# A lookup's comparisons and the gated additions move from VectorE to GpSimd

## The chip, the cores and the metric

The kernel runs on one core of a Trainium2 chip. The metric is the time of one execution on the device in microseconds. Engines are named as in the profile: PE is TensorE (PEld its weight loads), DVE is VectorE, ACT is ScalarE, POOL is GpSimd, SP is SyncE, which here issues the transfers.

## The reference

Two transformer layers on x of shape (4, 512, 512), each with a modulated normalisation before, and a gated sum after, each of its two parts:

```python
h = _layernorm(x, axis=-1) * (1 + ca) + sa
x = x + ga * _L0_attn_ref(h, ...)[0]     # 32 query heads, 8 key heads of 64, RoPE, causal
h = _layernorm(x, axis=-1) * (1 + cb) + sb
x = x + gb * _L0_ffn_ref(h, ...)         # causal attention, 16 heads of 32
...                                      # layer 1: ca, sa, ... from its own modulation
x = x + ga * _L1_attn_ref(h, ...)        # attention above the diagonal, 16 heads of 32
h = _layernorm(x, axis=-1) * (1 + cb) + sb
x = x + gb * _L1_ffn_ref(h, lut, gate_idx, up_idx, down_idx)
```

The last part is a gated MLP whose weights are looked up: `w = lut[idx]`, with 16 values in `lut` and three index arrays of 1376 x 512.

## The kernel before

**Stages.** After a short start come 16 GQA iterations (four chunks of heads for each of four batches) of 32 steps, then 8 batches of 64 steps of the attention with 16 heads (four of layer 0, "lower", four of layer 1, "upper"), then the MLP. All steps of the first two stages are one loop, `for step in steps`, that each engine runs with its own list of work; what stands in a step, and in which order, is written out by hand, and semaphores do the rest. Each engine works its instructions off in order.

**The ring of a unit.** One step deals with one unit: 128 query rows of one head, with 1 to 4 blocks of 128 keys. PE makes the scores of units s and s + 1 in the even step s (`pe_scores`). DVE takes the negated row maximum of unit s in step s (`dve_max`, L287). ACT forms the exponential and its sum (`act_exp`, L334). DVE takes the reciprocal of the sums of units s - 2 and s - 1 in the even step s (`dve_reciprocal`, L300). POOL scales the unit by it (`pool_norm`, L347) at its step s, for which it has to wait for DVE's step s + 2. PE transposes unit s - 4 in step s (`pe_turn`, L249), and DVE or ACT evicts it. The scores have three banks, so PE's scores of a unit wait for the exponential three units before.

**The lookup.** The 32 index pieces (128 x 528) are turned into weights under the first two stages, one piece for each GQA iteration and two for each batch, one for each half of its 64 steps. For a piece, ACT converts the indices to bf16 (`idb`), then come 16 terms: `eq = (idb == k)` into one of two buffers (L631), and `acc = eq * lut[k] + acc` (L648; the first term is L645). In the kernel before DVE does both, and it makes the comparison of the next term ahead of each product (`dve_compare` in `dve_terms`). A term may overwrite a buffer of `eq` when the term two before has been added (`s_acc`). After the 16th term ACT takes the high part and DVE the low part, and SP stores the piece.

**The gated sums.** When PE has a tile of an output projection, DVE multiplies it with the gate (`dve_gate`, L380), adds it into x a step later (`dve_add`, L385), and a step after that takes the statistics for the next normalisation (`dve_stats`). There are four such tiles in a GQA iteration, in a batch (in its first half) and in an MLP batch, 112 in all; the 16 of the MLP are dealt with in its own loop.

**POOL** has the normalisations, in the GQA iterations two additions of RoPE (`qn`, L1177, and twice `kn`, L1182, at odd steps 3 to 17, ahead of the normalisation of that step), and the powers of the layer norms.

Of the kernel before, what the change touches and what calls it, by code (L numbers as in the profile page):

```python
# [22 lines left out]
ALU = mybir.AluOpType  # L23
# [6 lines left out]
TT = S // P  # L30
# [20 lines left out]
def at(it, per, n):  # L51

    return n if it is None else it * per + n
# [296 lines left out]
class Gated:  # L350
# [21 lines left out]
    def dve_gate(self, dve, r, t, bank):  # L372
# [6 lines left out]
            dve.wait_ge(self.s_x, n - 1)  # L379
        dve.tensor_tensor(self.tmp[:, t % 2, :], bank[:, :], self.gate[:, :], ALU.mult).then_inc(self.s_tmp, 1)  # L380

    def dve_add(self, dve, r, t):
        n = r * TT + t
        dve.wait_ge(self.s_tmp, n + 1)
        dve.tensor_tensor(self.x[:, t, :], self.x[:, t, :], self.tmp[:, t % 2, :], ALU.add).then_inc(self.s_x, 1)  # L385
# [202 lines left out]
class Lookup:  # L588
# [35 lines left out]
        act.wait_ge(self.s_acc, at(job, self.NLUT, self.NLUT))  # L624
        act.activation(self.w[:, 0, :], self.acc, ACT.Copy).then_inc(self.s_hi, 1)

    def dve_compare(self, dve, job, k):
        if k >= 2:

            dve.wait_ge(self.s_acc, at(job, self.NLUT, k - 1))  # L630
        dve.tensor_scalar(self.eq[:, k % 2, :], self.idb[:, :], float(k), None, ALU.is_equal).then_inc(self.s_eq, 1)  # L631

    def dve_terms(self, dve, job, count):

        for _ in range(count):
            k = self.n
            if k == 0:
                dve.wait_ge(self.s_idb, at(job, 1, 1))
                self.dve_compare(dve, job, 0)
            if k + 1 < self.NLUT:  # L640
                self.dve_compare(dve, job, k + 1)
            dve.wait_ge(self.s_eq, at(job, self.NLUT, k + 1))
            e = self.eq[:, k % 2, :]
            if k == 0:
                dve.tensor_scalar(self.acc, e, self.lut[:, 0:1], None, ALU.mult).then_inc(self.s_acc, 1)  # L645
            else:
                dve.wait_ge(self.s_acc, at(job, self.NLUT, k))
                dve.scalar_tensor_tensor(out=self.acc, in0=e, scalar=self.lut[:, k:k + 1], in1=self.acc,  # L648
                                         op0=ALU.mult, op1=ALU.add).then_inc(self.s_acc, 1)
            self.n += 1  # L650
# [19 lines left out]
def build_layers(nc, c, bank, consts, layers, x_in, w, rec_srcs, mha_srcs, lookup, w_cols, h_gqa, h_heads, h_mlp, x_dram, out, gate_row, next_norm):  # L670
# [14 lines left out]
    ITS = NCH * B  # L685
# [6 lines left out]
    NB = 2 * B  # L692
# [10 lines left out]
    at = lambda name, offset, shape, dt=F32: c.at(name, base + offset, shape, dt)  # L703
# [65 lines left out]
    res = Gated(c)  # L769
    lk = Lookup(c, *lookup, 0, idb, eq, lut_w)  # L770
# [63 lines left out]
    ADD_Q_AT, ADD_K_AT = (3, 7, 11, 15), (5, 9, 13, 17)  # L834
    G_VAR_AT, G_POW_AT, G_RSTD_AT, G_XN_AT = 3, 3, 5, 6
    G_SHIFT_AT, G_SPLIT_AT = (12, 14, 16, 18), (13, 15, 17, 19)
    G_TERMS_AT = (7, 9, 11, 13, 15, 17, 18, 18, 19, 22, 22, 23, 26, 26, 27, 27)
    G_CONVERT_AT, G_HI_AT, G_LO_AT = 5, 29, 30
    QKV_AT, WO_AT = 18, 1
    LAST = ITS - B  # L840
    VECTORS_AT, SQRT_AT, SCALE_AT = 1, 2, 4

    gates = {}
# [21 lines left out]
    PARTS = MSTEPS // len(JOBS)  # L865
    AHEAD = JOBS.index(("q", 0))
    GATE_AT = PARTS * (JOBS.index(("o", 0)) + 1)
# [4 lines left out]
    PIECES = 2  # L872
    LUT_STEPS = MSTEPS // PIECES
    CONVERT_AT, HI_AT, LO_AT = 2, 27, 28
    TERMS_AT = [4 + k * 7 // 5 for k in range(lk.NLUT)]
    O_SPLIT_AT = 26
    NEXT_Q, NEXT_K, NEXT_V, NEXT_O = 8, 15, 24, 26
    NEXT_AT = {(B - 1, NEXT_Q + k): k for k in range(KT)}
# [32 lines left out]
    def gqa_at(t):  # L911

        return divmod(t, STEPS) if t < GQA + G_SPLIT_AT[-1] + 1 else (None, None)
# [12 lines left out]
    def first_of(q):  # L926

        first.x = first.xn = xs[q]
        first.hh = h[:, :, :, :].rearrange("p z k s -> p k z s") if q == 0 else hh
        first.banks = bank[2:6] if q < 2 else [bank[6], bank[7]] * 2  # L930
        return q
# [21 lines left out]
    with nc.Block() as block:  # L953
# [188 lines left out]
        @block.gpsimd  # L1142
        def _(pool):
            _, ident_b, mask_lower, mask_upper, last_col, row_fix = consts
            pool.memset(ident[:, :], 0.0).then_inc(s_zero, 1)
            pool.memset(s_sil[:, :, :, :], 0.0).then_inc(s_zero, 1)
            pool.memset(ident_b[:, :], 0.0).then_inc(s_zero, 1)
            pool.memset(mask_lower[:, :], 0.0).then_inc(s_zero, 1)
            pool.memset(mask_upper[:, :], 0.0).then_inc(s_zero, 1)
            pool.memset(last_col[:, :], 0.0).then_inc(s_zero, 1)  # L1150
            pool.memset(row_fix[:, :], 1.0).then_inc(s_zero, 1)
            pool.wait_ge(s_zero, 7)
            for t in (ident, ident_b):
                pool.affine_select(out=t[:, :], in_=t[:, :], compare_op=ALU.not_equal, fill=1.0, base=0,
                                   pattern=[[-1, P]], channel_multiplier=1).then_inc(s_const, 1)

            pool.affine_select(out=mask_lower[:, :], in_=mask_lower[:, :], compare_op=ALU.is_ge, fill=NEG, base=0,
                               pattern=[[-1, P]], channel_multiplier=1).then_inc(s_const, 1)

            pool.affine_select(out=mask_upper[:, :], in_=mask_upper[:, :], compare_op=ALU.is_ge, fill=NEG, base=-1,  # L1160
                               pattern=[[1, P]], channel_multiplier=-1).then_inc(s_const, 1)
            pool.memset(last_col[:, P - 1:P], 1.0 / S).then_inc(s_const, 1)

            pool.affine_select(out=row_fix[:, :], in_=row_fix[:, :], compare_op=ALU.is_ge, fill=float(TT), base=P - 2,
                               pattern=[[0, 1]], channel_multiplier=-1).then_inc(s_const, 1)
            norm.pool_start(pool)
            first.pool_start(pool)
            first.pool(pool, first_of(0))
            first.pool(pool, first_of(1))
            for step in steps:  # L1170
                it, s = gqa_at(step)
                if it is not None:
                    i = target(it, "q")
                    if i is not None and s in ADD_Q_AT:
                        t = ADD_Q_AT.index(s)
                        pool.wait_ge(s_rq, TT * i + t + 1)
                        pool.tensor_tensor(qn[:, t, :], qn[:, t, :], rn[:, t % 2, 0:QC], ALU.add).then_inc(s_qadd, 1)  # L1177
                    if i is not None and s in ADD_K_AT:
                        t = ADD_K_AT.index(s)
                        pool.wait_ge(s_rkv, TT * i + t + 1)  # L1180
                        for d in (1, 0):
                            pool.tensor_tensor(kn[:, t, :, d, :], kn[:, t, :, 0, :],  # L1182
                                               rn[:, t % 2, QC:].rearrange("p (g e) -> p g e", e=HD), ALU.add).then_inc(s_kadd, 1)
                    nrm, q = norm_job(it)
                    if nrm is not None and s == G_POW_AT:
                        nrm.pool(pool, q)
                it, s = heads_at(step)
                if it is not None and s == POW_AT:
                    norm.pool(pool, B - 1 + it)
                u = fl.unit_at(step)  # L1190
                if u is not None:
                    fl.pool_norm(pool, u)

        @block.scalar
        def _(act):
# [181 lines left out]
        def _(dve):  # L1377
# [102 lines left out]
            for step in steps:  # L1480
                gi, gs = gqa_at(step)
                it, s = heads_at(step)
                if step in gates:
                    r, t = gates[step]
                    res.dve_gate(dve, r, t, bank[6])
                if it is not None:
                    n, z = divmod(s - GATE_AT, PARTS)
# [12 lines left out]
                if g is not None:  # L1500
# [1 line left out]

                        dve.wait_ge(first.s_t, KT * B)
                    fl.dve_lo(dve, g, output_of(g))
                if step - 1 in gates:
                    res.dve_add(dve, *gates[step - 1])
                if step - 2 in gates and gates[step - 2][0] >= LAST:
                    r, t = gates[step - 2]
                    dve.wait_ge(res.s_x, r * TT + t + 1)
                    norm.dve_stats(dve, t)  # L1510
                if gi is not None:
                    i = target(gi, "q")
                    if i is not None and gs in ROPE_Q_AT:
                        t = ROPE_Q_AT.index(gs)
                        n = TT * i + t
# [8 lines left out]
                    if i is not None and gs in ROPE_KV_AT:  # L1524
                        t = ROPE_KV_AT.index(gs)
                        n = TT * i + t
# [24 lines left out]
                    if 0 <= gi < ITS:  # L1551
                        lk.dve_terms(dve, gi, G_TERMS_AT.count(gs))
                        if gs == G_LO_AT:
                            lk.dve_lo(dve, gi)
                    if gi == ITS - 1:
                        if gs == VECTORS_AT:
                            rec.dve_vectors(dve)
                        k, z = divmod(gs - SCALE_AT, 4)
# [8 lines left out]
                if it is not None:  # L1567
                    r, q = ITS - 1 + it, norm_of(B - 1 + it)
                    n, z = divmod(s - GATE_AT, PARTS)
                    if 0 <= n < TT and z == 1:  # L1570
                        res.dve_add(dve, r, n)
                    if 0 <= n < TT and z == 2:
                        dve.wait_ge(res.s_x, r * TT + n + 1)
                        norm.dve_stats(dve, n)
                    if s == VAR_AT:
# [24 lines left out]
                    if it < NB:  # L1600
                        piece, z = divmod(s, LUT_STEPS)
                        if z in TERMS_AT:
                            lk.dve_terms(dve, ITS + it * PIECES + piece, 1)
# [6 lines left out]
            for c in range(F_FILL, MLP + F_LAG):  # L1610
# [7 lines left out]
                b, n = divmod(c - F_LAG, NC_)  # L1618
                if c >= F_LAG and n == NC_ - 1:
                    r = LAST_R + 1 + b  # L1620
# [552 lines left out]
```

## Time and profile before

| | |
|---|---|
| median of 3 runs | 2529.25 us (2528.59 to 2532.76) |
| profiled execution | 2529.65 us, its span 2527.6 us |
| mean granted clock of PE, share of full speed | 0.975 |
| busy share of the span | PE 95%, DVE 70%, ACT 48%, POOL 34% |

Busy shares are means over stages with different limits. Times in the views are microseconds from the span's start, and a view of idle time names the engine whose result ended it.

### The profile page before, as it was taken

What the parts mean: (1) busy time and instruction counts of PE and PEld (TensorE: products, weight loads), DVE (VectorE), ACT (ScalarE), POOL (GpSimd) and SP (SyncE); (2) the same over time, 40 slices, a digit from 0 to 9 for tenths busy, and PEclk for the clock granted to TensorE, in tenths of its full rate; (3) what the DMA queues carried; (4) which work ended last, traced back from release to release, by engine and by line L of the source; (5) the groups of instructions that cost most, each with busy time, mean ns of one, the idle gap of its engine ahead of it and who ended that gap; (6) DMA issues with size and microseconds to landing.
All of it is one profiled execution on the core that took longest, in us unless ns stands there. A gap on an engine that the chain in (4) does not pass through costs nothing. (4 is left out here: it accounts for less than half of the span.)

```text
span 2527.6 us, 43160 instructions
## 1 busy us (share of the span) xinstructions
PE 2398.3 (95%) x13984; PEld 1629.2 (64%) x13984; DVE 1764.0 (70%) x4221; ACT 1213.7 (48%) x3463; POOL 846.9 (34%) x1251
## 2 busy tenths in 40 slices
PE   5899999999999999988899999999999999999996
PEld 3556666666666666654666666666666665888885
DVE  5777878888788878879387877868787877312222
ACT  2355544554454444444356657675665656211111
POOL 2333444444444444332144444443433434000000
PEclk8999999999999999997999999999999999999998
DMA  9234221312232221222222122322212142702100
GB/s 345 98 109 110 101 85 64 106 65 94 85 110 85 101 81 58 81 89 80 101 97 101 56 76 92 119 68 80 101 48 85 65 177 82 278 34 71 38 18 37
DMA packets 101613, 238.34 MB, mean 94 GB/s; under 512 B 19688, under 2 KB 23784, under 8 KB 96784
## 3 DMA queue, kind: packets, MB, share of 16 engines
q1 hardware_dynamic: 101392, 235.60, 26.3%
q8 instruction: 114, 1.87, 0.3%
q14 instruction: 107, 0.88, 0.1%
HBM read 155.28 MB, written 80.30 MB: 93 GB/s over the span
## 5 line engine op out<-in xcount | busy, mean ns | idle before, releaser
L347 POOL TENSOR_SCALAR lay_w<-lay_w,lay_rs 128x128 f32<-128x128 f32 (+3 forms) x1024 | 692.1, 684 | 1225.2 <-DVE lay_rs L300 1224.3
L334 ACT ACTIVATE lay_w<-bank,lay_nmax 128x128 f32<-128x128 f32 (+3 forms) x1024 | 541.8, 529 | 784.1 <-DVE lay_nmax L287 764.6
L287 DVE TENSOR_REDUCE lay_nmax<-bank 128x1 f32<-128x128 f32 (+3 forms) x1024 | 492.6, 482 | 343.4 <-PE bank L237 340.0
L249 PE MATMUL bank<-all_ident,lay_w 128*128 128x128 f32 x2560 | 459.2, 279 | 21.5 <-ACT lay_pt L317 9.8
L648 DVE SCALAR_TENSOR_TENSOR lay_lut_w<-lay_eq,lay_lut,lay_lut_w 128x528 f32<-128x528 bf16 x480 | 415.7, 866 | 1.7
L249 PEld LDWEIGHTS bank<-all_ident,lay_w 128*128 128x128 f32 x2560 | 306.0, 143 | 74.7 <-issue 28.3
L317 ACT ACTIVATE lay_pt<-bank 128x128 f32<-128x128 f32 (+3 forms) x768 | 319.8, 416 | 67.3 <-PE bank L249 66.0
L233 PE MATMUL bank<-lay_kt,lay_qt 64*128 64x128 f32 (+3 forms) x1024 | 259.1, 492 | 16.3 <-ACT lay_w L334 15.4
L1655 PE MATMUL bank<-lay_f_h,lay_f_w 128*128 128x512 f32 (+1 forms) x1056 | 253.9, 393 | 0.0
L233 PE MATMUL bank<-lay_m_kt,lay_m_qt 32*128 32x256 f32 (+3 forms) x1024 | 236.6, 485 | 6.0 <-ACT lay_w L334 5.6
L1655 PEld LDWEIGHTS bank<-lay_f_h,lay_f_w 128*128 128x128 f32 (+1 forms) x1056 | 195.0, 186 | 43.3 <-issue 0.6
L1655 PE MATMUL bank<-lay_m_h,lay_m_wqkv 128*128 128x512 f32 x768 | 212.3, 411 | 7.6 <-issue 7.6
L1655 PE MATMUL bank<-lay_wo,lay_ot 128*128 128x512 f32 x768 | 209.0, 412 | 0.0
L1655 PE MATMUL bank<-lay_wq,lay_h 128*128 128x512 f32 x768 | 198.8, 409 | 10.5 <-DVE lay_h L545 7.0
L334 ACT ACTIVATION_READ_ACCUMULATOR lay_w<-bank,lay_nmax 128x1 f32 x1024 | 203.4, 199 | 0.0
L1409 DVE TENSOR_TENSOR lay_f_hh<-lay_f_act,lay_f_hh 128x512 fp32r<-128x512 f32 (+1 forms) x44 | 30.4, 692 | 242.0 <-ACT lay_f_hh L1275 242.0
L631 DVE TENSOR_SCALAR lay_eq<-lay_idb 128x528 bf16<-128x528 bf16 x512 | 176.6, 350 | 1.8
L233 PEld LDWEIGHTS bank<-lay_kt,lay_qt 64*128 64x128 f32 x1024 | 97.2, 188 | 115.8 <-issue 68.1
L1655 PEld LDWEIGHTS bank<-lay_wq,lay_h 128*128 128x128 f32 x768 | 144.0, 195 | 40.8 <-issue 8.7
L272 PE MATMUL bank<-lay_pt,lay_v 128*64 128x512 f32 (+3 forms) x1024 | 168.6, 451 | 0.0
L319 DVE COPY lay_pt<-bank 128x512 f32<-128x512 f32 (+1 forms) x256 | 140.2, 548 | 31.6 <-PE bank L249 27.8
L1655 PEld LDWEIGHTS bank<-lay_m_h,lay_m_wqkv 128*128 128x128 f32 x768 | 136.4, 191 | 30.8 <-issue 7.8
(157 smaller groups left out, 2952.7 us busy)
## 6 DMA issues: line engine op xcount, KB each, us to landing
h_work<-lay_hh SPq DMA_DIRECT2D x60, 512.0 KB, 3.0
lay_h<-h_work SPq DMA_DIRECT2D x15, 2048.0 KB, 7.8
x_work<-lay_x SPq DMA_DIRECT2D x24, 1024.0 KB, 4.7
lay_x<-x_work SPq DMA_DIRECT2D x24, 1024.0 KB, 6.0
w_work<-lay_lut_w SPq DMA_DIRECT2D x32, 528.0 KB, 3.1
lay_f_w<-w_work SPq DMA_DIRECT2D x11, 1536.0 KB, 12.0
lay_m_h<-h_work SPq DMA_DIRECT2D x8, 2048.0 KB, 7.9
lay_lut_w<-in_idx_dram SPq DMA_DIRECT2D x32, 264.0 KB, 2.8
```

Source lines behind the costliest of these rows:

```text
L233: pe.matmul(self.scores(v)[:, 0:n * P], q(h)[rows, i * P:(i + 1) * P], k(h)[rows, k0 * P:(k0 + n) * P], start=True, stop=False)
L249: mm = pe.transpose(self.bank[self.TURNED[u % len(self.TURNED)]][:, to * P:(to + 1) * P], self.w[:, u % self.WR, m * P:(m + 1) * P], self. ...
L272: mm = pe.matmul(self.bank[self.VALUES][a * hd:(a + 1) * hd, c0:c1], v(h, j), self.pt[:, o:o + c1 - c0], start=(m == 0), stop=(lower and m ...
L287: dve.tensor_reduce(self.nmax[:, u % self.SMALL:u % self.SMALL + 1], self.scores(u)[:, 0:n * P], AX, ALU.max, negate=True).then_inc(self.s ...
L317: eng.activation(dst, src, ACT.Copy).then_inc(self.s_pt_act, 1)
L319: eng.tensor_copy(dst, src).then_inc(self.s_pt_dve, 1)
L334: act.activation(self.w[:, u % self.WR, 0:n * P], self.scores(u)[:, 0:n * P], ACT.Exp, bias=self.nmax[:, k:k + 1], accum_out=self.sums[:, ...
L347: pool.tensor_scalar(w, w, self.rs[:, k:k + 1], 1.0, ALU.mult, ALU.mult).then_inc(self.s_norm, 1)
L631: dve.tensor_scalar(self.eq[:, k % 2, :], self.idb[:, :], float(k), None, ALU.is_equal).then_inc(self.s_eq, 1)
L648: dve.scalar_tensor_tensor(out=self.acc, in0=e, scalar=self.lut[:, k:k + 1], in1=self.acc, op0=ALU.mult, op1=ALU.add).then_inc(self.s_acc, 1)
L1409: dve.tensor_tensor(f_hh[0:r, c % 2, 1, :], f_act[0:r, c % F_ACTS, :], f_hh[0:r, c % 2, 0, :].bitcast(F32), ALU.subtract).then_inc(s_flo, 1)
L1655: mm = pe.matmul(out, lhs(a), rhs(e), start=(k == 0 and z == 0), stop=(k == KT - 1 and z == 2))
```

## The change

POOL makes the 512 comparisons (`pool_compare`) and 96 of the 112 additions into x (`pool_add`); those of the MLP stay on DVE. Both stand at the end of POOL's step, behind its normalisation. The terms on DVE have no comparison of their own any more and wait for `s_eq`. The terms' steps are spread (`G_TERMS_AT`) or moved by one (`TERMS_AT`); the comparison of a term at step s is issued at POOL's step s - 1 for an even s and s - 2 for an odd one (`G_EQ_AT`, `EQ_AT`). So the odd steps 9, 13, 17, 21 and 25 of a GQA iteration hold two comparisons each, and 5, 11, 15 and 19 of a half batch. The additions are issued at steps 19, 23, 27 and 31 of a GQA iteration and 11, 15, 19 and 23 of a batch, behind the comparisons of the same step; the statistics follow one step later than before.

```diff
+    def pool_add(self, pool, r, t):
+        n = r * TT + t
+        pool.wait_ge(self.s_tmp, n + 1)
+        pool.tensor_tensor(self.x[:, t, :], self.x[:, t, :], self.tmp[:, t % 2, :], ALU.add).then_inc(self.s_x, 1)
...
-    def dve_compare(self, dve, job, k):
+    def pool_compare(self, pool, job, k):
+        if k == 0:
+            pool.wait_ge(self.s_idb, at(job, 1, 1))
         if k >= 2:
-            dve.wait_ge(self.s_acc, at(job, self.NLUT, k - 1))
-        dve.tensor_scalar(self.eq[:, k % 2, :], self.idb[:, :], float(k), None, ALU.is_equal).then_inc(self.s_eq, 1)
+            pool.wait_ge(self.s_acc, at(job, self.NLUT, k - 1))
+        pool.tensor_scalar(self.eq[:, k % 2, :], self.idb[:, :], float(k), None, ALU.is_equal).then_inc(self.s_eq, 1)
     def dve_terms(self, dve, job, count):
         for _ in range(count):
             k = self.n
-            if k == 0:
-                dve.wait_ge(self.s_idb, at(job, 1, 1))
-                self.dve_compare(dve, job, 0)
-            if k + 1 < self.NLUT:
-                self.dve_compare(dve, job, k + 1)
             dve.wait_ge(self.s_eq, at(job, self.NLUT, k + 1))
...
-    G_TERMS_AT = (7, 9, 11, 13, 15, 17, 18, 18, 19, 22, 22, 23, 26, 26, 27, 27)
+    G_TERMS_AT = (7, 9, 10, 11, 13, 14, 15, 17, 18, 19, 21, 22, 23, 25, 26, 27)
+    G_EQ_AT = [2 * (s // 2) - 1 for s in G_TERMS_AT]
...
-    TERMS_AT = [4 + k * 7 // 5 for k in range(lk.NLUT)]
+    TERMS_AT = [5 + k * 7 // 5 for k in range(lk.NLUT)]
+    EQ_AT = [2 * (s // 2) - 1 for s in TERMS_AT]
...
                 u = fl.unit_at(step)
                 if u is not None:
                     fl.pool_norm(pool, u)
+                if gi is not None and 0 <= gi < ITS:
+                    for k, at_step in enumerate(G_EQ_AT):
+                        if at_step == gs:
+                            lk.pool_compare(pool, gi, k)
+                if it is not None and it < NB:
+                    piece, z = divmod(s, LUT_STEPS)
+                    for k, at_step in enumerate(EQ_AT):
+                        if at_step == z:
+                            lk.pool_compare(pool, ITS + it * PIECES + piece, k)
+                if step + 1 in gates:
+                    res.pool_add(pool, *gates[step + 1])
+                if it is not None:
+                    n, z = divmod(s + 1 - GATE_AT, PARTS)
+                    if 0 <= n < TT and z == 0:
+                        res.pool_add(pool, ITS - 1 + it, n)
...
-                if step - 1 in gates:
-                    res.dve_add(dve, *gates[step - 1])
-                if step - 2 in gates and gates[step - 2][0] >= LAST:
-                    r, t = gates[step - 2]
+                if step - 3 in gates and gates[step - 3][0] >= LAST:
+                    r, t = gates[step - 3]
...
-                    if 0 <= n < TT and z == 1:
-                        res.dve_add(dve, r, n)
-                    if 0 <= n < TT and z == 2:
+                    if 0 <= n < TT and z == 3:
                         dve.wait_ge(res.s_x, r * TT + n + 1)
                         norm.dve_stats(dve, n)
```

## Rows read from the trace of the kernel before

**Rows 1.** The page's first part: busy us, share of the span, instructions

```profile
PE 2398.3 (95%) x13984; PEld 1629.2 (64%) x13984; DVE 1764.0 (70%) x4221; ACT 1213.7 (48%) x3463; POOL 846.9 (34%) x1251
```

**Rows 2.** Busy time by stretch; the three last numbers: PE's clock, DMA, GB/s

```profile
364.50:432.10 67.60, 66.89 (x411) 45.04 (x410) 54.41 (x129) 32.27 (x100) 28.72 (x44) 1.00 0.22 79
...
1123.90:1250.10 126.20, 102.75 (x457) 65.32 (x455) 76.65 (x192) 49.88 (x127) 26.92 (x36) 0.84 0.31 106
...
1472.60:1527.90 55.30, 54.33 (x343) 34.80 (x342) 43.58 (x113) 31.02 (x97) 24.38 (x33) 1.00 0.21 74
1527.90:1581.30 53.40, 53.11 (x349) 34.68 (x349) 39.84 (x100) 38.25 (x110) 23.05 (x32) 1.00 0.22 79
```

**Rows 3.** POOL in order of time: start, us, line, operation; merged rows have a count

```profile
383.00 1.34 POOL L1177 TENSOR_TENSOR lay_qn<-lay_qn,lay_rn 128x512 f32<-128x512 f32 x1
...
399.30 0.69 POOL L347 TENSOR_SCALAR lay_w<-lay_w,lay_rs 128x512 f32<-128x512 f32 x1 [1.30 <-DVE lay_rs L300]
...
1473.26 1.36 POOL L347 TENSOR_SCALAR lay_w<-lay_w,lay_rs 128x512 f32<-128x512 f32 x2 [0.93 <-DVE lay_rs L300]
...
1484.42 1.70 POOL L347 TENSOR_SCALAR lay_w<-lay_w,lay_rs 128x384 f32<-128x384 f32 x2 [3.35 <-DVE lay_rs L300]
...
1490.58 0.72 POOL L347 TENSOR_SCALAR lay_w<-lay_w,lay_rs 128x128 f32<-128x128 f32 x2 [1.16 <-DVE lay_rs L300]
```

**Rows 4.** PE in order of time, two transposes

```profile
400.32 0.61 PE L249 MATMUL bank<-all_ident,lay_w 128*128 128x128 f32 x4
...
1493.32 0.28 PE L249 MATMUL bank<-all_ident,lay_w 128*128 128x128 f32 x1
```

**Rows 5.** DVE's groups: count, busy us, mean ns, idle before and what ended it

```profile
L287 DVE TENSOR_REDUCE lay_nmax<-bank 128x1 f32<-128x128 f32 (+3 forms) x1024 | 492.6, 482 | 343.4 <-PE bank L237 340.0
L648 DVE SCALAR_TENSOR_TENSOR lay_lut_w<-lay_eq,lay_lut,lay_lut_w 128x528 f32<-128x528 bf16 x480 | 415.7, 866 | 1.7
L631 DVE TENSOR_SCALAR lay_eq<-lay_idb 128x528 bf16<-128x528 bf16 x512 | 176.6, 350 | 1.8
...
L385 DVE TENSOR_TENSOR lay_x<-lay_x,lay_tmp 128x512 f32<-128x512 f32 x112 | 82.9, 741 | 0.7
...
L380 DVE TENSOR_TENSOR lay_tmp<-bank,lay_gate 128x512 f32<-128x512 f32 x112 | 76.4, 682 | 21.1 <-PE bank L1655 15.3 <-issue 3.7 <-PE bank L665 2.1
```

**Rows 6.** POOL's groups, shapes apart

```profile
L347 POOL TENSOR_SCALAR lay_w<-lay_w,lay_rs 128x128 f32<-128x128 f32 x256 | 110.5, 441 | 249.1 <-DVE lay_rs L300 248.3
L1177 POOL TENSOR_TENSOR lay_qn<-lay_qn,lay_rn 128x512 f32<-128x512 f32 x64 | 85.5, 1335 | 11.3 <-DVE lay_rn L1390 11.3
L1182 POOL TENSOR_TENSOR lay_kn<-lay_kn,lay_rn 128x128 f32<-128x128 f32 x128 | 56.4, 462 | 11.0 <-DVE lay_v L1532 11.0
```

**Rows 7.** DVE in order of time

```profile
381.99 0.15 DVE L300 RECIPROCAL lay_rs<-lay_sums 128x2 f32<-128x2 f32 x1
...
383.11 1.79 DVE L648 SCALAR_TENSOR_TENSOR lay_lut_w<-lay_eq,lay_lut,lay_lut_w 128x528 f32<-128x528 bf16 x1
...
425.43 0.15 DVE L300 RECIPROCAL lay_rs<-lay_sums 128x2 f32<-128x2 f32 x1
...
1484.06 0.15 DVE L300 RECIPROCAL lay_rs<-lay_sums 128x2 f32<-128x2 f32 x1
...
1484.46 0.29 DVE L631 TENSOR_SCALAR lay_eq<-lay_idb 128x528 bf16<-128x528 bf16 x1
...
1487.39 0.77 DVE L648 SCALAR_TENSOR_TENSOR lay_lut_w<-lay_eq,lay_lut,lay_lut_w 128x528 f32<-128x528 bf16 x1
1488.07 0.28 DVE L287 TENSOR_REDUCE lay_nmax<-bank 128x1 f32<-128x128 f32 x1
...
1522.43 0.15 DVE L300 RECIPROCAL lay_rs<-lay_sums 128x2 f32<-128x2 f32 x1
...
1538.83 0.15 DVE L300 RECIPROCAL lay_rs<-lay_sums 128x2 f32<-128x2 f32 x1
...
1576.55 0.15 DVE L300 RECIPROCAL lay_rs<-lay_sums 128x2 f32<-128x2 f32 x1
```

More of the change, by code:

```diff
@@ L1170, in _ @@
             for step in steps:
-                it, s = gqa_at(step)
+                gi, gs = it, s = gqa_at(step)
                 if it is not None:
```

## The prediction

> **What bounds the kernel now.** I read the page's busy line first, then the busy time by stretch, the instruction groups of DVE and POOL, and last the order of time around the lookup. The reader is to see that PE sets the pace: it is busy 95% of the span [rows 1], and one GQA iteration away from the ends has 66.89 us of PE work in 67.60 us, one half of a lower batch of the second stage 54.33 of 55.30 or 53.11 of 53.40 [rows 2]. In the stretches that hold the lookup there is about 1 us in 60 to win. DVE in the same stretches is busy 54.41, 43.58 and 39.84 us, so a lighter DVE shortens nothing unless it is DVE that PE waits for.
>
> What can be lost is larger, because everything hangs in one ring: scores (PE), row maximum (DVE), exponential (ACT), reciprocal of the sums (DVE, once for two units, two steps later), normalisation (POOL), and the transpose (PE, four steps after the scores). How much a late reciprocal may cost is the gap between the end of a normalisation and the transpose that takes it. In the GQA iteration one unit is normalised at 399.30 + 0.69 = 399.99 and transposed at 400.32, 0.33 us later [rows 3, 4]; in the second stage one of a pair that takes 0.72 us from 1490.58 is ready at 1490.94 and transposed at 1493.32, 2.4 us later [rows 3, 4]. I use the middle, 1.3 us, as what a stretch can lose before PE stands.
>
> **What moves.** 512 comparisons leave DVE (176.6 us) and 96 of the 112 additions into x (0.741 us each, 71 us) [rows 5]. On POOL an addition of this shape is the q addition's, 1335 ns [rows 6], so 128 us. The trace has no comparison on POOL. Its nearest row is the normalisation, also one tensor input and one output: 1.36 us for two of 128x512, 0.68 each [rows 3]; with 16 more columns I take 0.70. The lower bound is the 441 ns of the 128x128 group, the upper one the 1335 ns of the addition with two tensor inputs [rows 6]. POOL then holds 847 + 512 x 0.70 + 128 = 1333 us, half the span: not full. No table is loaded and no DMA is added. SP's store of x now waits for POOL's last addition at step 31, where it waited for DVE's at step 33 of the same count, and the next use of x is at step 20 of the following iteration, so that costs nothing.
>
> The Trainium skill (GPSIMD Engine Reference, section 3.1) gives 1.8 cycles per element as the best loop, 769 ns measured for 512 elements. By that figure the comparison would take an estimated 0.79 us and the sum below would grow by an estimated 0.09 x 15 x 30 = 41 us; the trace's 0.68 us for 512 columns decides here.
>
> **The new wait.** POOL runs its queue in order. The comparison for a term of an even step s stands at POOL's step s - 1, behind the normalisation of unit s - 1, and that one waits for the reciprocal which DVE gives in step s. DVE then ends its own step s by waiting for that comparison. Queued behind this wait on DVE are the maximum of step s + 1, the evictions, and the next reciprocal; ACT's exponential waits for the maximum, POOL's next normalisation for the reciprocal, PE for both. So DVE, which made the comparison itself in 350 ns [rows 5], now waits for a whole round through POOL. The terms of odd steps are asked for one step earlier, and their round is mostly covered by the odd step's own maximum.
>
> POOL and DVE also exclude each other: a product-and-add of DVE that started at 383.11 beside POOL's addition (383.00, 1.34 us) took 1.79 us, where an undisturbed one takes 0.77 and lets the next start after 0.68 [rows 3, 7]. It therefore also stands behind whatever POOL has started next: the second comparison where two are issued together, or the addition into x.
>
> The Trainium skill (SBUF - State Buffer, section Who interferes with whom) says that the port pair of the two engines is held for the whole instruction by whoever starts first, when DVE reads two SBUF inputs. By that rule this blocking applies to every pair here; the 1.79 us agree. Without the rule and the row the sum would be the 2670 us given under the rivals.
>
> **The sum, by the round of a pair of steps**, from one reciprocal to the next. Reciprocal to first normalisation 0.36 (1484.06 to 1484.42 [rows 3, 7]); two normalisations 1.04 (the mean of 0.72 and 1.36 [rows 3]); comparison 0.70; product-and-add 0.68; maximum 0.40 (482 ns less the 0.08 by which rows overlap [rows 5]); reciprocal 0.07, by the same overlap.
> - Terms in both steps of the pair: 0.36 + 1.04 + 0.70 + 0.70 (behind the second comparison) + 0.68 + 0.40 + 0.68 + 0.40 + 0.07 = 5.03 us.
> - A term in the even step alone: 0.36 + 1.04 + 0.70 + 0.68 + 0.40 + 0.40 + 0.07 = 3.65 us.
> - A term in the odd step alone: 0.36 + 1.04 + 0.70 + 0.68 + 0.40 + 0.07 = 3.25 us.
>
> *GQA iteration*, ten pairs, steps 8 to 26: five with two terms (10, 14, 18, 22, 26) 25.15, five with an odd term 16.25. POOL's k additions fall into three of the first kind, 3 x 0.92 (two of 462 ns each [rows 6]), its q additions into three of the second, 3 x 1.34; two products stand behind an addition into x, 2 x 1.34. On DVE three gates and three evictions lie in the round, 6 x 0.6 (682 ns less the overlap [rows 5]). Together 25.15 + 16.25 + 2.76 + 4.02 + 2.68 + 3.60 = 54.5 us. Before, these ten pairs took 425.43 - 381.99 = 43.44 [rows 7]. Less 1.3: 9.7 us.
>
> *Second half of a batch*, eleven pairs, steps 6 to 26 of the half: four with two terms 20.12, four even 14.60, three odd 9.75, and 2.2 of three evictions and two splits in odd steps (estimates of 0.33 and 0.6, by their sizes, from the gate's row): 46.7. Before: 1576.55 - 1538.83 = 37.72 [rows 7]. Less 1.3: 7.7 us.
>
> *First half*: the same 44.5, 1.0 of evictions, four gates 2.4, two statistics 1.2 (as the gate), and four products behind an addition into x, of whose 1.34 about 1.0 each lies in the round: 53.1. Before: 1522.43 - 1484.06 = 38.37 [rows 7]. Less 1.3: 13.4 us.
>
> PE has nothing to catch up with afterwards (about 1 us per stretch), so these add. I count 14 of the 16 GQA iterations, since the last has 23 us of idle PE already [rows 2] and the first also waits elsewhere: 14 x 9.7 + 8 x (13.4 + 7.7) = 305 us. Upper batches are taken as lower ones. The profiled execution took 2529.65 us (span 2527.6 and 2.05 around it; the median is 2529.25, 0.4 below), so 2529.65 + 305 = **2834 us**.
>
> **How far it may be off.** A comparison of 1.34 us adds 0.64 x 15 x 30 = 288 (15 comparisons in the round of each of 30 stretches): 3122. One of 0.44 takes off 117: 2717. Without the exclusion a pair with two terms loses 0.70 and the products behind additions lose their wait: 3.5 per GQA iteration, 6.6 and 4.8 per half, 14 x 3.5 + 8 x 11.4 = 140: 2670. With a comparison of 0.44 besides, some 80 less: about 2590. PE's clock works the other way: where PE stood often, in the last GQA iteration, 1.2 GHz was granted for part of the time (share 0.84, against 1.00 in the full stretches [rows 2]); 3% of the 2000 us concerned would be 60, part of it under the new waits.
>
> **Rivals.**
> 1. *Faster: the wait falls into idle DVE time.* DVE loses 248 us of work, and its lateness is what PE waits for in places. For it: DVE has 13.2 us idle in a GQA iteration [rows 2], and in steps 10 and 14 a rope stands between reciprocal and term. Against: PE's idle time is all there is to win, 0.7 x 14 + 8 x (1.0 + 0.3) = 20 us; half of it gives 2520. It decides if POOL's round (2.1 us and more) ends before DVE comes to the term, that is if DVE has 2 us of its own work there; at step 6 of a first half it came to the comparison 0.40 us after the reciprocal (1484.06 and 1484.46 [rows 7]). Chance 0.07.
> 2. *No difference*: the round eats all slack but no more. 0.03, 2530.
> 3. *Hidden but for the first halves*: only the additions hurt, 8 x 6.6 = 53: 2582. 0.04.
> 4. *The comparison costs like an addition*: 3122, above 3020. For it: nothing but the missing row. 0.06.
> 5. *POOL itself is full*: with 45 us of work in 67.6 it isn't.
>
> **How the numbers follow.** The round through POOL has 0.80. Its own range runs from 2620, between the sum without exclusion and that with the cheap comparison too, to 3020, two thirds of the way to the dear comparison or some clock lost besides. Below lie cases 1 to 3 (0.14), above it case 4 (0.06), so this range is also the one given. Slower by more than 0.2% (about what a measurement here can tell from no change): 0.80 + 0.04 + 0.06 = 0.90; within 0.2%: 0.03; faster: 0.07.
>
> **What the profile would show.** The waits list has DVE's product (the second line of the lookup's term) waiting for POOL's lay_eq, 1 to 2 us each in even steps, some 200 to 400 us in all; it isn't in the list now. POOL's comparison group has 512 instructions of about 0.7 us, DVE is busy about 1520 us, POOL about 1330, PE as before but 85% of the span. A GQA iteration takes 77 us, the two halves of a batch about 69 and 61. PE's transposes wait for POOL's lay_w. I am wrong if DVE's new waits end with PE's stretches unchanged (rival 1), or if the comparison's group is far from 0.7 us.

## The result: slower by 27%, beyond the range

The changed kernel takes 3211.01 us (median of 4 runs, 3200.92 to 3212.68) against 2531.01 for the kernel before, timed beside it: ratio 1.2682 [1.2665, 1.2699]. The direction was forecast, the size was not: 2834 was predicted, and 3211 lies above the range.

The profile after (its own time 3212.68, span 3210.6, mean granted clock 0.877). First the page's busy line, to set against [rows 1]:

```profile
PE 2746.0 (86%) x13984; PEld 1809.4 (56%) x13984; DVE 1616.1 (50%) x3613; ACT 1213.2 (38%) x3463; POOL 1690.2 (53%) x1859
```

PE's 95% has become 86%, DVE is idle half the time, and POOL has twice its work, 1690 us where 1333 was predicted. The stretches of [rows 2] after the change, same columns: one GQA iteration, the first and the second half of a lower batch, then the whole GQA stage and the whole second stage (each from the first row maximum to the one that begins the next stretch):

```profile
433.60:521.30 87.70, 76.03 (x411) 49.99 (x410) 46.85 (x110) 32.12 (x100) 57.03 (x64) 0.90 0.17 61
1867.90:1950.95 83.05, 70.29 (x339) 42.29 (x338) 42.21 (x92) 30.76 (x96) 49.21 (x53) 0.82 0.13 48
1950.95:2027.07 76.12, 66.74 (x355) 40.75 (x354) 36.01 (x84) 38.57 (x110) 43.84 (x48) 0.87 0.15 53
...
83.60:1545.40 1461.80, 1238.40 (x6531) 814.35 (x6532) 823.68 (x1894) 561.71 (x1681) 919.82 (x1013) 0.88 0.20 70
1545.40:2823.20 1277.80, 1087.09 (x5522) 663.91 (x5520) 652.29 (x1460) 568.34 (x1646) 748.45 (x804) 0.84 0.17 62
```

67.60, 55.30 and 53.40 us have become 87.70, 83.05 and 76.12. Each grew by 20 to 28 us, the other iterations and halves by 13 us and more, and no engine is busy throughout, so time went into waiting. The same 411 matmuls of a GQA iteration hold PE for 76.03 us in place of 66.89. A lower granted clock, 0.90 there and no longer 1.00, is a part of that. Another is that fewer of them run side by side: the 64 matmuls of the scores (L233) have a mean of 530 ns in place of 482, 10% more, but hold PE for 18.1 us in place of 14.9, 21% more.

The groups of the operations that moved, with those of DVE's product and the normalisation (count, busy us, mean ns, idle before and its releaser), to set against [rows 5, 6]:

```profile
L638 POOL TENSOR_SCALAR lay_eq<-lay_idb 128x528 bf16<-128x528 bf16 x512 | 850.4, 1663 | 32.3
L347 POOL TENSOR_SCALAR lay_w<-lay_w,lay_rs 128x128 f32<-128x128 f32 (+3 forms) x1024 | 568.9, 564 | 1031.0 <-DVE lay_rs L300 1031.0
L650 DVE SCALAR_TENSOR_TENSOR lay_lut_w<-lay_eq,lay_lut,lay_lut_w 128x528 f32<-128x528 bf16 x480 | 450.3, 938 | 873.1 <-POOL lay_eq L638 869.5 <-DVE lay_hh L550 3.4
...
L385 POOL TENSOR_TENSOR lay_x<-lay_x,lay_tmp 128x512 f32<-128x512 f32 x96 | 122.8, 1280 | 27.0 <-DVE lay_tmp L380 22.0
```

A comparison takes 1663 ns on POOL, where 700 was forecast and DVE took 350. DVE's product has 873 us of idle time in front of it, nearly all for POOL's comparison; before it had 1.7. The list of waits (engine, line and what it waited for: us, times, longest):

```profile
ACT lay_w L334 <- DVE lay_nmax L287: 1482.6, 724, 7.9
POOL lay_w L347 <- DVE lay_rs L300: 1031.0, 508, 21.1
DVE lay_lut_w L650 <- POOL lay_eq L638: 869.5, 430, 3.6
...
PEld bank L233 <- ACT lay_w L334: 204.1, 239, 7.5
```

One round of a pair of steps, POOL and then DVE in order of time:

```profile
466.96 1.53 POOL L638 TENSOR_SCALAR lay_eq<-lay_idb 128x528 bf16<-128x528 bf16 x1
470.18 0.59 POOL L347 TENSOR_SCALAR lay_w<-lay_w,lay_rs 128x384 f32<-128x384 f32 x1 [1.68 <-DVE lay_rs L300]
470.73 0.87 POOL L1186 TENSOR_TENSOR lay_kn<-lay_kn,lay_rn 128x128 f32<-128x128 f32 x2
471.58 0.58 POOL L347 TENSOR_SCALAR lay_w<-lay_w,lay_rs 128x384 f32<-128x384 f32 x1
472.25 3.72 POOL L638 TENSOR_SCALAR lay_eq<-lay_idb 128x528 bf16<-128x528 bf16 x2
```

```profile
469.82 0.15 DVE L300 RECIPROCAL lay_rs<-lay_sums 128x2 f32<-128x2 f32 x1
...
473.82 0.77 DVE L650 SCALAR_TENSOR_TENSOR lay_lut_w<-lay_eq,lay_lut,lay_lut_w 128x528 f32<-128x528 bf16 x1 [2.59 <-POOL lay_eq L638]
474.50 0.68 DVE L287 TENSOR_REDUCE lay_nmax<-bank 128x1 f32<-128x512 f32 x1
476.00 0.77 DVE L650 SCALAR_TENSOR_TENSOR lay_lut_w<-lay_eq,lay_lut,lay_lut_w 128x528 f32<-128x528 bf16 x1 [0.82 <-POOL lay_eq L638]
476.69 0.28 DVE L287 TENSOR_REDUCE lay_nmax<-bank 128x1 f32<-128x128 f32 x1
476.89 0.15 DVE L300 RECIPROCAL lay_rs<-lay_sums 128x2 f32<-128x2 f32 x1
```

The reader sees the ring closed: the reciprocal (469.82) lets POOL normalise (470.18), behind both normalisations and the k additions come two comparisons (472.25), DVE stands 2.59 us for the first and 0.82 for the second, and only then come the maximum and the next reciprocal (476.89), for which POOL stands. DVE and POOL wait for each other in turn, and this round takes 7.07 us.

### The profile page after: what moved, and what is told of

Read it like the earlier page. It is cut to its first block, busy times and chain, and to the rows that moved or that the text cites. A ratio compares the mean times of both kernels' runs of the same rounds, so it can differ in the third digit from the quotient of the medians.

```text
span 3210.6 us, 43147 instructions
## 1 busy us (share of the span) xinstructions
PE 2746.0 (86%) x13984; PEld 1809.4 (56%) x13984; DVE 1616.1 (50%) x3613; ACT 1213.2 (38%) x3463; POOL 1690.2 (53%) x1859
## 4 chain that ended last, share of the span: by engine, by line
PE 36%; POOL 34%; issue 14%; DVE 13%; ACT 1%; DMA 1%; POOLq 0%; SPq 0%; DVEq 0%; ACTq 0%
POOL lay_eq L638 21%; PE bank L1670 18%; POOL lay_w L347 9%; PE bank L233 6%; DVE lay_lut_w L650 5%; PE bank L667 4%; PE bank L272 3%; PE bank L249 3%; DVE lay_nmax L287 3%; POOL lay_qn L1181 2%; DVE lay_rs L300 2%; POOL lay_kn L1186 2%; PE bank L237 1%; DVE lay_pt L319 1%; DVE lay_tmp L380 1%
## 5 line engine op out<-in xcount | busy, mean ns | idle before, releaser
L347 POOL TENSOR_SCALAR lay_w<-lay_w,lay_rs 128x128 f32<-128x128 f32 (+3 forms) x1024 | 568.9, 564 | 1031.0 <-DVE lay_rs L300 1031.0
L650 DVE SCALAR_TENSOR_TENSOR lay_lut_w<-lay_eq,lay_lut,lay_lut_w 128x528 f32<-128x528 bf16 x480 | 450.3, 938 | 873.1 <-POOL lay_eq L638 869.5
L638 POOL TENSOR_SCALAR lay_eq<-lay_idb 128x528 bf16<-128x528 bf16 x512 | 850.4, 1663 | 32.3
L249 PE MATMUL bank<-all_ident,lay_w 128*128 128x128 f32 x2560 | 519.2, 307 | 247.4 <-ACT lay_pt L317 177.2
L249 PEld LDWEIGHTS bank<-all_ident,lay_w 128*128 128x128 f32 x2560 | 339.9, 159 | 332.1 <-issue 300.1
L233 PE MATMUL bank<-lay_m_kt,lay_m_qt 32*128 32x256 f32 (+3 forms) x1024 | 333.6, 550 | 61.7 <-ACT lay_w L334 58.8
L233 PE MATMUL bank<-lay_kt,lay_qt 64*128 64x128 f32 (+3 forms) x1024 | 298.1, 529 | 30.0 <-ACT lay_w L334 28.8
L1670 PE MATMUL bank<-lay_wo,lay_ot 128*128 128x512 f32 x768 | 239.4, 458 | 0.0
L233 PEld LDWEIGHTS bank<-lay_m_kt,lay_m_qt 32*128 32x128 f32 x1024 | 125.1, 207 | 179.9 <-ACT lay_w L334 121.0
L233 PEld LDWEIGHTS bank<-lay_kt,lay_qt 64*128 64x128 f32 x1024 | 116.0, 205 | 148.3 <-ACT lay_w L334 83.1
L1670 PEld LDWEIGHTS bank<-lay_wo,lay_ot 128*128 128x128 f32 x768 | 161.8, 224 | 30.7
```

What stands on the lines that cost most here:

```text
L233: pe.matmul(self.scores(v)[:, 0:n * P], q(h)[rows, i * P:(i + 1) * P], k(h)[rows, k0 * P:(k0 + n) * P], start=True, stop=False)
L249: mm = pe.transpose(self.bank[self.TURNED[u % len(self.TURNED)]][:, to * P:(to + 1) * P], self.w[:, u % self.WR, m * P:(m + 1) * P], self. ...
L347: pool.tensor_scalar(w, w, self.rs[:, k:k + 1], 1.0, ALU.mult, ALU.mult).then_inc(self.s_norm, 1)
L638: pool.tensor_scalar(self.eq[:, k % 2, :], self.idb[:, :], float(k), None, ALU.is_equal).then_inc(self.s_eq, 1)
L1670: mm = pe.matmul(out, lhs(a), rhs(e), start=(k == 0 and z == 0), stop=(k == KT - 1 and z == 2))
```

## The experiments

Two questions were put to the chip. Which part of the change costs the time? And is it the round (theory), or POOL's occupation, the additions, the exclusion or the spreading (rivals)? Runs 1 to 4 share one chip and its runs of before (median 2530.07), 5 to 8 another (2532.58), 9 to 11 a third (2527.54). Runs 2, 3, 4 and 8 were timed several times and have an interval; from the others, timed once, only differences of 70 us and more are read.

**1. What one comparison costs by itself.** Added to the kernel before, at the end of POOL's queue:

```diff
+ for _ in range(12): pool.tensor_scalar(t_b[:, :], t_a[:, :], 3.0, None, ALU.is_equal)
+ ... then the same with other sizes, types and operations
```

> The kernel before, with forms of POOL's tensor_scalar run twelve times each behind its last normalisation, where POOL is otherwise idle: the comparison of 528 and of 264 bf16 columns, one multiplication, two multiplications and comparison with multiplication on the same bf16 tiles, then comparison, one and two multiplications of 128x512 f32 in place. If the comparison is dear in itself, the 528 columns take 1.5 us here too, and one of the forms shows which part of it (type, operation or number of operations) is dear. If it was stretched by DVE's use of the shared port, it takes about 0.7 us here. The time of the kernel stays within 1% of before, as POOL is off the path in the MLP.

2534.82 us. The groups by line (x count: minimum/median/maximum ns, first and last start, shape). In order: comparison, half a comparison, one multiplication, column times constant, comparison times constant; then in f32, 512 columns: one multiplication, and column times constant as in the normalisation:

```profile
L1214 POOL TENSOR_SCALAR lay_t_b<-lay_t_a x12: 1528/1530/1840, 2178.3 to 2196.5; 128x528 bf16<-128x528 bf16 x12
L1217 POOL TENSOR_SCALAR lay_t_b<-lay_t_a x12: 867/869/933, 2198.1 to 2208.6; 128x264 bf16<-128x264 bf16 x12
L1220 POOL TENSOR_SCALAR lay_t_b<-lay_t_a x12: 1530/1531/1544, 2209.6 to 2227.3; 128x528 bf16<-128x528 bf16 x12
L1223 POOL TENSOR_SCALAR lay_t_b<-lay_t_a,lay_t_s x12: 707/708/1137, 2229.0 to 2238.2; 128x528 bf16<-128x528 bf16 x12
L1226 POOL TENSOR_SCALAR lay_t_b<-lay_t_a x12: 1976/1977/1991, 2239.0 to 2261.7; 128x528 bf16<-128x528 bf16 x12
...
L1234 POOL TENSOR_SCALAR lay_t_f<-lay_t_f x12: 1490/1492/1497, 2283.4 to 2300.7; 128x512 f32<-128x512 f32 x12
L1237 POOL TENSOR_SCALAR lay_t_f<-lay_t_f,lay_t_s x12: 695/700/1012, 2302.3 to 2311.3; 128x512 f32<-128x512 f32 x12
```

The comparison is dear in itself: 1530 ns on an otherwise idle POOL. Neither the type nor the comparing makes it so, since one plain multiplication takes as long. What is exceptional is the normalisation's own form, 0.70 us, the row from which the prediction took its price.

**2. The additions alone** (comparisons back on DVE in their old steps):

```diff
-                        if at_step == gs:
-                            lk.pool_compare(pool, gi, k)
...
+ (dve_compare and both term lists as in the kernel before)
```

> Additions into x on POOL, comparisons on DVE at the old steps. If the round of DVE through POOL at the comparisons is the loss: 2530 to 2585 us, as nothing on DVE waits for an addition but the statistics a step later. If the additions, which hold POOL for 1.28 us each and the port with it, are what costs: over 2800 us.

2532.49 us, ratio 1.001 [1.000, 1.002]. Moving 96 additions costs nothing that can be told from no change.

**3. The comparisons alone** (additions back on DVE):

```diff
-                if step + 1 in gates:
-                    res.pool_add(pool, *gates[step + 1])
+                if step - 1 in gates:
+                    res.dve_add(dve, *gates[step - 1])
+ ... (the batches likewise, and the statistics one step earlier again)
```

> Comparisons on POOL as in the changed kernel, additions on DVE as before. If the round at the comparisons is the loss: 3100 to 3180 us, nearly all of it stays, less the wait of some products behind additions. If the additions are the loss: under 2800 us.

3149.04 us, ratio 1.2445 [1.2426, 1.2463]: 619 of the 680 us. The additions add the other 61 on top of late comparisons, though nothing without them.

**4. The spreading alone** (the kernel before with the new places of the terms; everything stays on DVE):

```diff
-    G_TERMS_AT = (7, 9, 11, 13, 15, 17, 18, 18, 19, 22, 22, 23, 26, 26, 27, 27)
+    G_TERMS_AT = (7, 9, 10, 11, 13, 14, 15, 17, 18, 19, 21, 22, 23, 25, 26, 27)
-    TERMS_AT = [4 + k * 7 // 5 for k in range(lk.NLUT)]
+    TERMS_AT = [5 + k * 7 // 5 for k in range(lk.NLUT)]
```

> Only the terms' steps as in the changed kernel; comparisons and additions on DVE. If only the round through POOL costs, 2520 to 2540 us. If the new places of the terms themselves delay the maxima: over 2600 us.

2511.81 us, ratio 0.9925 [0.9911, 0.9940]: this part alone is a gain. The GQA stage and the second stage of this kernel:

```profile
83.80:1228.70 1144.90, 1087.60 (x6531) 734.02 (x6532) 921.22 (x2211) 563.00 (x1681) 483.21 (x697) 0.97 0.26 89
1228.70:2122.90 894.20, 871.67 (x5522) 557.48 (x5520) 703.37 (x1747) 566.28 (x1646) 372.62 (x516) 0.99 0.25 89
```

The same two stages of the kernel before:

```profile
83.80:1250.20 1166.40, 1113.67 (x6531) 741.37 (x6532) 926.70 (x2210) 563.12 (x1681) 461.65 (x697) 0.97 0.26 88
1250.20:2141.40 891.20, 864.99 (x5522) 557.21 (x5521) 695.60 (x1747) 567.75 (x1646) 368.88 (x516) 0.98 0.25 89
```

The whole gain lies in the GQA stage. In the iteration of [rows 2] the scores hold PE for 14.9 us before and for 13.3 in run 4, with the same 64 matmuls of 482 ns mean. Before, then run 4:

```profile
L233 PE MATMUL bank<-lay_kt,lay_qt 64*128 64x256 f32 (+3 forms) x64 | 14.9, 482 | 0.0
...
L233 PE MATMUL bank<-lay_kt,lay_qt 64*128 64x256 f32 (+3 forms) x64 | 13.3, 482 | 0.0
```

No matmul became shorter; more of them ran side by side. The scores at one place of this iteration, before and in run 4, four matmuls each:

```profile
425.20 2.19 PE L233 MATMUL bank<-lay_kt,lay_qt 64*128 64x512 f32 x4
...
419.12 1.13 PE L233 MATMUL bank<-lay_kt,lay_qt 64*128 64x512 f32 x4
```

**5 and 9. Which form is the fast one.** As run 1, with other operations:

```diff
+ done(pool.tensor_scalar(t_b[:, :], t_a[:, :], t_s[:, 0:1], None, ALU.is_equal))   # and so on
```

> The kernel before with six more forms of the 128x528 bf16 tensor_scalar on GpSimd at its end, twelve of each, each waited for: (a) comparison with a 128x1 column as its scalar, (b) the same times a constant, (c) one multiplication by a column, (d) two multiplications by constants, (e) subtraction of a column and a multiplication by a constant, (f) column times constant, as in the normalisation. If the column makes the form fast: a, b, c, e, f near 0.75 us, d near 1.5 or 2.0. If the pair mult, mult does: d and f 0.75, the others 1.5 to 2.0. If only the exact form of the normalisation is fast: f alone 0.75. The time stays at about 2535.

> The kernel before with eight more forms of the 128x528 bf16 tensor_scalar on GpSimd at its end, twelve of each: (a) is_equal twice, (b) multiplication then is_equal, (c) add twice, (d) multiplication then add, (e) max then min, (f) column times constant, (g) two multiplications by constants, (h) one subtraction of a constant. If any pair of equal operations is fast: a, c, g near 0.65 us, which would make a cheap comparison of a. If only the pair of multiplications is: f 0.71, g 0.63, every other 1.5 to 2.1.

2529.07 and 2524.47 us. Medians for 128x528 bf16, from the same view as in run 1: comparison with a column 1604 ns, one multiplication by a column 1607, column subtracted and multiplied 2053, comparison with a column times a constant 2052, is_equal twice 1974, multiplication then is_equal 1975, add twice 1977, max then min 1968, one subtraction 1530. Fast were these alone: multiplication then multiplication 631, multiplication then addition 631, column times constant 708. The expectation "only the pair of multiplications" missed the multiplication with addition. No comparison tried was fast, so no cheap comparison was at hand.

**6. Half the comparison.**

This kernel leaves out half of every lookup; a memset clears `eq` once at the start, and DVE's products keep all 528 columns.

```diff
- pool.tensor_scalar(self.eq[:, k % 2, :], self.idb[:, :], float(k), None, ALU.is_equal)
+ pool.tensor_scalar(self.eq[:, k % 2, 0:264], self.idb[:, 0:264], float(k), None, ALU.is_equal)
```

> The changed kernel with comparisons of 264 of the 528 columns (half of each lookup is left out; the number of instructions, waits and their order stay). If the length of the comparison stands in the round of each pair of steps, 15 times in each of 30 stretches: 0.66 us off each (1.53 to 0.87) gives 3211 - 0.66 x 15 x 30 = 2914, 2850 to 2960. If the round costs by its waits and their number whatever the comparison takes: over 3100.

2910.58 us: 300 us off for 0.66 us of each comparison. The length of the comparison stands in the round.

**7. One pair of steps earlier.**

```diff
-    G_EQ_AT = [2 * (s // 2) - 1 for s in G_TERMS_AT]
+    G_EQ_AT = [2 * (s // 2) - 3 for s in G_TERMS_AT]   # EQ_AT likewise
```

> The changed kernel with each comparison issued two steps earlier, so that it stands behind the normalisations of the pair before. The work of every engine is the same. If the time was lost because the comparison starts only after the reciprocal of the step that needs it: DVE's product rarely waits for it, 2560 to 2750. If GpSimd is simply full (some 60 us of work in 67.6), or if the two engines lose the time to their exclusion: 3000 or more.

2737.07 us: 474 of the 680 us are gone with the same work on every engine. So POOL was not simply full. Its waits show what is left, and a GQA iteration shows how busy POOL is then:

```profile
PEld bank L249 <- POOL lay_w L347: 208.6, 181, 3.1
DVE lay_lut_w L650 <- POOL lay_eq L638: 180.1, 198, 2.4
PE bank L249 <- POOL lay_w L347: 173.6, 169, 2.9
```

```profile
386.40:462.20 75.80, 67.60 (x411) 45.50 (x409) 47.29 (x109) 32.55 (x100) 62.05 (x64) 0.98 0.21 71
```

DVE's product waits 180 us, no longer 870, and PE now waits for normalisations that stand behind comparisons in POOL's queue. POOL is busy 62 of 76 us.

**8. Spreading and additions without the comparisons** (the list of run 4 in the kernel of run 2):

```diff
-    G_TERMS_AT = (7, 9, 11, 13, 15, 17, 18, 18, 19, 22, 22, 23, 26, 26, 27, 27)
+    G_TERMS_AT = (7, 9, 10, 11, 13, 14, 15, 17, 18, 19, 21, 22, 23, 25, 26, 27)
... (TERMS_AT as in run 4)
```

> The changed kernel with the comparisons back on VectorE: terms spread, additions on GpSimd. If the additions cost nothing and the spreading saves 19 us: 2512, ratio 0.9925. If the additions cost something that idle time hid in the kernel with the old spread: over 2522. If they free VectorE where the spread terms need it: below 2505.

2512.51 us, ratio 0.9919 [0.9895, 0.9942]. It beats the kernel before and the changed one, as run 4 does, and runs 4 and 8 can't be told apart.

**10. The changed kernel with a cheap operation in the comparison's place** (the comparison is left out).

```diff
- pool.tensor_scalar(self.eq[:, k % 2, :], self.idb[:, :], float(k), None, ALU.is_equal)
+ pool.tensor_scalar(self.eq[:, k % 2, :], self.idb[:, :], 1.0, 1.0, ALU.mult, ALU.mult)
```

> The changed kernel with each comparison replaced by the pair of multiplications by one that took 0.63 us alone (the comparison is left out; shape, buffers, waits and order stay). If the round of the prediction stands and only its comparison was mis-sized: 2834 - 0.07 x 15 x 30 = 2803, and by the slope between the comparisons of 1.53 and 0.88 us, 462 us of time for each us, 2911 - 0.25 x 462 = 2796; 2760 to 2850. If below a certain length something else sets the round (DVE's own work, the exclusion): 2870 or more.

2832.44 us. That this lies 2 us from the forecast for the change is chance: for a comparison of 0.63 us the forecast's own formula gives 2803. Its group:

```profile
L638 POOL TENSOR_SCALAR lay_eq<-lay_idb 128x528 bf16<-128x528 bf16 x512 | 321.0, 636 | 0.0
```

**11. The same operation, one pair earlier** (the edits of runs 7 and 10 together).

> The kernel with comparisons one pair of steps earlier (2737), each replaced by the same pair of multiplications (the comparison is left out). If the 225 us that were left there above the kernel with spread terms and additions (2512) were GpSimd's time for the comparisons, standing ahead of the normalisations: 2510 to 2570. If they were the order itself, a comparison of the next pair that waits for DVE's product and holds up the normalisations behind it: 2640 or more.

2506.26 us. DVE's product waits for POOL only 11 us:

```profile
POOL lay_eq L638 <- DVE lay_lut_w L650: 43.7, 31, 3.5
DVE lay_lut_w L650 <- POOL lay_eq L638: 11.3, 17, 0.8
...
PEld bank L249 <- POOL lay_w L347: 7.6, 21, 1.0
```

Late and cheap costs 2832, early and dear 2737, late and dear 3211, early and cheap 2506. Either cause alone loses 231 to 326 us above the last, both together 705. With the earlier order and the cheap operation no loss is left against run 8's 2512, so the rival that run 7's remainder is the order itself (2640 us or more in run 11) has fallen; and a full POOL isn't the whole cause, since run 7 has the same work.

## Why the prediction missed

**The step that failed is the price of the comparison**, a term of the sum; the prediction itself had named a group far from 0.7 us as a sign of being wrong. "Its nearest row is the normalisation, also one tensor input and one output", hence 0.70 us. The likeness in shape was the wrong likeness: the normalisation is a pair of multiplications, one of the few fast forms, and a comparison takes 1.53 us alone and 1.66 in the kernel. The "upper" bound, the addition's 1335 ns, was no bound either. The prediction's own formula, corrected in this term alone, gives:

| comparison, us (undisturbed) | formula, 2834 + (c - 0.70) x 15 x 30 | measured |
|---|---|---|
| 0.63 (run 10) | 2803 | 2832 |
| 0.88 (run 6) | 2915 | 2911 |
| 1.53 (the change) | 3208 | 3211 |

The agreement is closer than its parts. With 1.53 the formula has 14 x 22.2 = 310 us for the GQA stage and 8 x (25.9 + 20.2) = 368 for the second; measured are 1461.8 - 1166.4 = 295 and 1277.8 - 891.2 = 387. The GQA term is too large and the other too small, and they cancel. The count of 14 GQA iterations was a slip of the same kind: the first and the last, left out, grew by 16 us each as well, though the last had 23 us of idle PE.

**The new wait** is where it was put: DVE's product for an even step's comparison, with the maximum and the next reciprocal queued behind it. Run 7 shows it by moving only the comparison's place. Its size was 928 us (869.5 and 58.9 for the first product of a job), not 200 to 400. PE was forecast to wait for POOL's lay_w; in the changed kernel it waits for ACT's exponential (204.1 us in the list), which waits for DVE's maximum. Long waits of PE for lay_w appear in run 7 only.

**The exclusion was placed wrongly.** A first product was charged 0.70 us for standing behind the second comparison. It takes this form instead:

```profile
459.66 3.03 POOL L638 TENSOR_SCALAR lay_eq<-lay_idb 128x528 bf16<-128x528 bf16 x2
```

```profile
461.23 1.12 DVE L650 SCALAR_TENSOR_TENSOR lay_lut_w<-lay_eq,lay_lut,lay_lut_w 128x528 f32<-128x528 bf16 x1 [0.85 <-POOL lay_eq L638]
```

Here the second comparison runs until 462.69, and the product beside it is done at 462.35, 0.35 us late. Where the product started first (473.82), it took its 0.77, and the second comparison 2.10 in place of 1.53: the cost fell on POOL.

```profile
473.87 2.10 POOL L638 TENSOR_SCALAR lay_eq<-lay_idb 128x528 bf16<-128x528 bf16 x1
```

In the round shown above the second product then waits 0.82 us for that comparison, and 0.57 of the comparison's length is this stretch. So the exclusion did cost time, in other places than charged; the rest is the comparison's own length. The 2670 us given for no exclusion, on which the lower end of the range rests, is a slip besides: 2834 less the 140 given is 2694.

**The additions** were charged 2 x 1.34 per GQA iteration and about 4 x 1.0 per first half: 14 x 2.68 + 8 x 4 = 70 us. Run 3 against the change gives 61 (680 less 619). They cost this only together with late comparisons. DVE's products hold it for 450.3 us in the changed kernel and for 70 us less in run 3, where no addition runs beside them:

```profile
L650 DVE SCALAR_TENSOR_TENSOR lay_lut_w<-lay_eq,lay_lut,lay_lut_w 128x528 f32<-128x528 bf16 x480 | 380.7, 793 | 839.3 <-POOL lay_eq L638 835.7 <-DVE lay_hh L550 3.4
```

In run 2 they take 420.1 us against 415.7 before [rows 5]: in the old order 10 of the 480 run beside an addition, in the changed kernel 62. Rival 3, the additions alone, is excluded.

**What could be won** was put at 20 us, from PE's idle time. Run 4 alone saves 18, and run 11, with DVE freed of the comparisons and POOL not in the way, is hardly below it (2506 against 2512, timed once). The GQA iteration of run 4 takes 66.4 us, below the 66.89 that PE was "busy" before: part of what counted as busy was matmuls of the scores that ran one behind the other and can run side by side (run 4). So PE's busy time was no floor. The edit that spreads the terms was not costed separately, and it was the only part with a gain. Rival 1's mechanism, the wait falling into idle DVE time, did not occur.

**The slack of 1.3 us** per stretch did not help. From the reciprocal of step 8 to that of step 28 the ten pairs took 62.2 us in place of 43.44 (18.8 more; the formula with 1.53 has 54.5 + 15 x 0.83 = 67.0), and the iteration grew by 20.1.

**The clock.** 0.88 and 0.84 were granted in the two stages, against 0.97 and 0.98 before, and PE's busy time grew by 348 us [rows 1], in part by the clock and in part because fewer matmuls ran side by side. How much of that lengthened the rounds and how much lay under the waits no run here separates. The table's agreement proves nothing on it, since the parts behind it cancel; this stays open.

**The chances.** "The comparison costs like an addition" had 0.06, with nothing for it "but the missing row". For an operation that no row of the trace shows, one row for its price and 6 in 100 for everything above it was too sure. Even that rival's 3122 is 3% short of the time, since the bound it was made from was too low.

## What to carry to other kernels

A price taken from the nearest row must share the operation, not only the shape and the count of inputs: if the program can't show it, time that instruction alone first. Before work moves to an idle engine, ask in which step its result is asked for, and what stands ahead of it in that engine's queue; 53% busy was no comfort here, since the wait stood in a ring between two engines. And undo a change of several parts one by one: one of these three was a gain of 0.75% that the comparisons hid.

## What the runs showed of the hardware

- On POOL, a 128x528 bf16 tensor-scalar took 1.53 to 1.61 us with one operation, 1.97 to 2.05 with most pairs, and 0.63 for a multiplication followed by a multiplication or an addition (0.71 where the first factor is a column). Two operations can be faster than one. The Trainium skill (GPSIMD Engine Reference, section 3.1) gives 769 ns as measured for 512 elements in the best case. Here the fast pairs took less for 528 columns and all other forms two to 2.7 times as much, so the measurements decide for each form.
- Product of DVE beside a comparison of POOL: 1.12 us where the comparison was running, 0.77 where the product began first, and then the comparison took 2.10 in place of 1.53. Beside an addition into x, in the changed kernel:

```profile
1899.43 1.89 DVE L650 SCALAR_TENSOR_TENSOR lay_lut_w<-lay_eq,lay_lut,lay_lut_w 128x528 f32<-128x528 bf16 x1 [0.95 <-POOL lay_eq L638]
```

```profile
1899.48 1.28 POOL L385 TENSOR_TENSOR lay_x<-lay_x,lay_tmp 128x512 f32<-128x512 f32 x1
```

  The product began 0.05 us ahead of the addition and yet took 1.89 us, while the addition took its usual time. The Trainium skill (SBUF — State Buffer, section Summary: rules for kernel authors) says that, where a DVE instruction has two SBUF inputs and a GpSimd one reads SBUF, the second to issue is blocked until the first finishes. By the starts that the profile gives, these rows don't follow it: the later addition wasn't held up, and a running comparison held the product up for 0.35 us only, not to its end.
